# Gate, choice and dispatch of a mixture-of-experts layer in one pass, and the degree sums inside the first experts

**Profile.** How to read it: one execution, slowest core, us unless ns; L and a number is a source line. 1 busy time by engine, 2 the same in 40 slices (tenths; PEclk the granted TensorE clock), 3 DMA queues, 4 the chain that set the end, 5 groups by cost and what they waited for, 6 DMA issues and landing times. The chain is left out here.

```text
span 4649.2 us, 76917 instructions
## 1 busy us (share of the span) xinstructions
PE 3304.4 (71%) x18703; PEld 2534.2 (55%) x18704; DVE 2340.2 (50%) x5426; ACT 851.8 (18%) x2471; POOL 2424.5 (52%) x2307
## 2 busy tenths in 40 slices
PE   5487887878788847169970466666666699926999
PEld 4254554545454746159970244444444489925998
DVE  7677878778883669123334344444444361121222
ACT  0122333223331300023320000000000034402332
POOL 0277777777775559750017577777777500022111
PEclk9688999889899855589995677777777799967999
DMA  2655556664442650322226433333333431163111
GB/s 92 217 152 155 156 151 169 172 175 129 131 126 67 160 182 0 124 75 70 70 86 220 135 105 106 106 106 105 106 106 106 87 119 48 46 227 116 54 54 45
DMA packets 524342, 541.38 MB, mean 116 GB/s; under 512 B 188297, under 2 KB 438202, under 8 KB 523386
## 3 DMA queue, kind: packets, MB, share of 16 engines
q0 software_dynamic: 104784, 270.32, 20.2%
q1 hardware_dynamic: 254144, 146.49, 11.9%
q10 hardware_dynamic: 165226, 122.43, 8.8%
HBM read 407.47 MB, written 131.48 MB: 116 GB/s over the span
## 5 line engine op out<-in xcount | busy, mean ns | idle before, releaser
L1589 POOL DMA_INDIRECT e_rows<-xn,e_rec x832 | 920.4, 1106 | 444.2 <-issue 228.8
L1670 PE MATMUL e_pa<-e_rows,e_pick 128*128 x1928 | 712.1, 527 | 575.1 <-DVE e_pick L1614 555.1
L1589 POOL DMA_INDIRECT e_rows<-y,e_rec x868 | 822.5, 948 | 310.9 <-issue 226.0
L1670 PEld LDWEIGHTS e_pa<-e_rows,e_pick 128*128 128x128 f32 x1928 | 464.3, 260 | 822.5 <-issue 749.7
L1670 PE MATMUL e_pa<-e_msg,e_pick 128*128 128x256 f32 x1856 | 581.1, 440 | 217.7 <-DVE e_msg L1610 216.3
L1670 PEld LDWEIGHTS e_pa<-e_msg,e_pick 128*128 128x128 f32 x1856 | 345.5, 207 | 427.2 <-DVE e_msg L1610 259.9
L1614 DVE TENSOR_SCALAR e_pick<-node_ids,e_rec 128x128 f32 x964 | 294.9, 369 | 472.3 <-SPq L1545 241.0
L2217 PE MATMUL x_po<-w,x_ht 128*128 x1744 | 402.9, 379 | 0.0
L1362 ACT ACTIVATE so_pick_lo<-iota,so_minus_lo 128x128 bf16<-128x128 f32 x832 | 249.8, 387 | 623.7 <-PE so_py L1377 436.8
L1659 PE MATMUL e_pe<-w_edge,e_attr 64*128 64x256 f32 x1856 | 353.8, 461 | 2.1 <-DVE so_moved L913 2.1
L2217 PEld LDWEIGHTS x_po<-w,x_ht 128*128 128x128 f32 x1744 | 319.1, 190 | 36.8
(11 more groups left out here) (296 smaller groups left out, 4729.6 us busy)
## 6 DMA issues: line engine op xcount, KB each, us to landing
e_attr<-in_attr_pairs ACTq DMA_DIRECT2D x464, 64.0 KB
xs<-zeros ACTq DMA_DIRECT2D x28, 516.0 KB
x_x<-xs SPq DMA_DIRECT2D x56, 258.0 KB, 2.7
e_rows<-y,e_rec POOLq DMA_INDIRECT x868, 2.8
xs<-zeros ACTq DMA_DIRECT2D x53, 256.0 KB
x_x<-xs SPq DMA_DIRECT2D x106, 128.0 KB
ys<-x_y ACTq DMA_DIRECT2D x106, 128.0 KB
so_ids<-ids_src ACTq DMA_DIRECT2D x64, 208.0 KB
```

The lines of the kernel that those rows point to most:

```text
L1589: pool.indirect_dma_start(out=rows[:, u, k], out_offset=None, in_=table, in_offset=bass.IndirectOffsetOnAxis(ap=rb[:, u, k, row_word:row_w ...
L1670: last = nc.tensor.matmul(pa[u % 2][:, 0:D], pick[:, u % 2, k], moving, start=k == 0, stop=k == PAIR - 1)
```

**Old kernel.**

| | share of the span | instructions |
|---|---|---|
| PE (TensorE matmul) | 71% | 18703 |
| DVE (VectorE) | 50% | 5426 |
| POOL (GpSimd) | 52% | 2307 |
| ACT (ScalarE) | 18% | 2471 |
| DMA, whole span | mean 116 GB/s | 524342 packets |

**Task.**

```python
def _L0_ffn_ref(x, Wg, bg, W1, b1, W2, b2):
    gate_scores = x @ Wg + bg
    _, idx = jax.lax.top_k(gate_scores, 2)
    mask = jax.nn.one_hot(idx, 8, dtype=x.dtype).sum(axis=-2)
    ...
    h = jax.nn.gelu(jnp.einsum('td,edh->teh', xf, W1) + b1[None], approximate=False)
    y = jnp.einsum('teh,ehd->ted', h, W2) + b2[None]
    out = jnp.einsum('ted,te->td', y, mf)

def _L1_gnn_ref(h6_all, edge_index, edge_weight, W, b, W1, b1, W2, b2):
    ...
    deg = jax.ops.segment_sum(ew_sl, row_sl, num_segments=N)
    dinv = jnp.where(deg > 0, jax.lax.rsqrt(deg), 0.0)
    ...

def _L1_ffn_ref(x, W1, b1, Wg, bg, Wd, bd):
    H = jax.nn.gelu(xf @ W1 + b1, approximate=False)
    probs = jax.nn.softmax((H @ Wg + bg) / TEMP, axis=-1)
    assign = jnp.argmax(probs, axis=-1)
    for e in range(8):
        y = H @ Wd[e] + bd[e]
        out = out + jnp.where((assign == e)[:, None], probs[:, e:e + 1] * y, 0.0)

x = x + _L0_gnn_ref(_layernorm(x), edge_index, edge_attr_64, ...)
x = x + _L0_ffn_ref(_layernorm(x)[None], ...)[0]
x = x + _L1_gnn_ref(_layernorm(x), edge_index, edge_weight, ...)
x = x + _L1_ffn_ref(_layernorm(x)[None], ...)[0]
```

**Patch.**

`gate_pass`, `choose` and `dispatch` become one phase, `gate_dispatch`. Its DVE ranks the scores seven tiles at a time, one piece of the selection in each step of the gate's pipeline, and carries the counts per expert from group to group. Each expert has a region of its own of 50 tiles in `xs`, so a row's place is known without the totals; `experts` reads where each chunk starts from a table (`starts`). The rows go from the tile in SBUF that normalisation wrote to the scatter, with the address of their result in a column beside them. The blank slots behind each region's last row are written by eight small scatters, and the zero fill of the whole list is gone. The degree sums are cut into 106 steps of 8 columns (before: 52 of 16) and run inside the loop of the first `experts`. That phase now scatters its results by node, and `m0` loads them in order. Of the edge records' 32 groups of 7 scatters, 15 go out one scatter per chunk of the first `experts` and 3 beside `m0`; before, 10 ran beside the gate, 2 beside the choice and 6 beside the experts.

```diff
+REGION = CAP * P
+NULL = EXPERTS * CAP
+XS_ROWS = (NULL + 1) * P
+HELD = 4 * GROUP
...
+def gate_dispatch(c, name, x_in, mv, eps, ident, consts, wg, bg_row, top, chunks, xs, rows_id, expert, starts, w1=None, b1=None, beside=None):
...
+        rows = c.sb(ctx, name + "_rows", [P, HELD, top, width], FP32)
...
+            def select(g, piece):
...
+                if piece == 0:
+                    dve.wait_ge(kept, (g + 1) * GROUP)
+                    if whole:
+                        then(nc.vector.tensor_reduce(part[:, 0], s, AX.X, ALU.max))
+                        nc.vector.tensor_tensor(probs[:, 0], s, part[:, 0]..., ALU.subtract).then_inc(shifted, 1)
+                if piece == 1 and whole:
+                    dve.wait_ge(raised, g + 1)
...
+                if piece == 2:
+                    for j in range(E):
...
+                if piece == 3:
+                    then(nc.vector.reduce_sum(order[:], won[:].rearrange("p j t e -> p t e j"), AX.X))
+                    nc.vector.tensor_scalar(mask[:, 0:GROUP], order[:], float(top), None, ALU.is_lt).then_inc(masked, 1)
...
+                if piece == 4:
+                    dve.wait_ge(counted, g + 1)
...
+                    nc.vector.tensor_tensor(carry[:, g + 1], carry[:, g], counts[:, GROUP], ALU.add)
...
+                if piece == 5:
...
+                        nc.vector.tensor_copy(place[:, tiles, 1], most[:, 0])
+                        nc.vector.tensor_tensor(place[:, tiles, 0], most[:, 1], most[:, 0], ALU.subtract).then_inc(placed, 1)
...
+                g, piece = divmod(s - 4 - GROUP, GROUP)
+                if s >= 4 + GROUP and g < GROUPS and piece < PIECES_OF and s < TILES + 4:
+                    select(g, piece)
+            steps(body)
+            for piece in range(PIECES_OF):
+                select(GROUPS - 1, piece)
...
+        def _(act):
...
+                    last = nc.scalar.activation(rows[:, t % HELD, :, code], rows_id[:, t], ACT.Copy)
+                    if top > 1:
+                        last = nc.scalar.activation(rows[:, t % HELD, 1, 0:D], rows[:, t % HELD, 0, 0:D], ACT.Copy)
...
+        @block.gpsimd
+        def _(pool):
+            for g in range(GROUPS):
+                pool.wait_ge(addressed, (g + 1) * GROUP)
+                pool.sem_inc(passed, 1)
+                pool.wait_ge(placed, g + 1)
+                pool.sem_inc(passed, 1)
+                for t in range(g * GROUP, (g + 1) * GROUP):
+                    for k in range(top):
+                        pool.indirect_dma_start(out=xs, out_offset=bass.IndirectOffsetOnAxis(ap=place[:, t, k:k + 1], axis=0),
+                                                in_=rows[:, t % HELD, k], in_offset=None).then_inc(gone[g % 4], 16)
...
-        if n < len(self.zero_fill):
-            to, zeros = self.zero_fill[n]
-            act.dma_start(to, zeros).then_inc(self.filled, 16)
...
@@ experts @@
-                sp.dma_start(x[:, u], xs[bass.ds(n * P, P), :]).then_inc(loaded[u], 16)
+                first = sp.value_load(starts[0:1, bass.ds(n, 1)], min_val=0, max_val=NULL * P)
+                sp.dma_start(x[:, u], xs[bass.ds(first, P), :]).then_inc(loaded[u], 16)
...
+                if degrees is not None and runs(s - 1):
+                    degrees.tensor_slot(pe, s - 1, 1 - u)
...
-                    pool.tensor_copy(at[:, u], rows_at[:, bass.ds(n, 1)]).then_inc(staged, 1)
...
+                    pool.indirect_dma_start(out=ys, out_offset=bass.IndirectOffsetOnAxis(ap=rows_at[:, n:n + 1], axis=0),
                                             in_=y[:, u], in_offset=None).then_inc(stored[u], 16)
+                    if units is not None:
+                        units.step(pool, n)
...
+                if degrees is not None and runs(s):
+                    degrees.vector_slot(dve, s, u)
...
@@ program @@
-            gate_pass(c, "g0", rows["x1"], mv, eps, rows["xn1"], scores, ident, wg0, bg0,
-                      beside=lambda b: scatter.part(b, "g0", 10))
...
-            choose(c, "c0", scores, TOP0, CHUNKS0, consts, place0, expert, beside=while_choosing)
...
-                dispatch(c, "d0", rows["xn1"], place0, TOP0, xs[0], beside=while_dispatching)
-            experts(c, "x0", xs[0], ys[0], CHUNKS0, expert, ident, HID0, w1, None, w2, b2,
-                    beside=lambda b: scatter.part(b, "x0", SORTS))
+            gate_dispatch(c, "g0", rows["x1"], mv, eps, ident, consts, wg0, bg0, TOP0, CHUNKS0, xs[0], rows_id, expert, starts,
+                          beside=fetch.both)
+            degrees = Degrees(c, ctx_f, deg, dinv, dinv_row, ident, iota)
+            experts(c, "x0", xs[0], ys[0], CHUNKS0, expert, starts, ident, HID0, w1, None, w2, b2, slots=slots, degrees=degrees,
+                    units=Spread(scatter, "x0u", CHUNKS0 // UNITS))
...
-            rows_pass(c, "m0", rows["x1"], ys[0], place0, TOP0, x_out=rows["x2"], norm=(eps, dinv, rows["y2"], None, None, agg))
+            rows_pass(c, "m0", rows["x1"], in_order, None, TOP0, x_out=rows["x2"], norm=(eps, dinv, rows["y2"], None, None, agg), in_order=True,
+                      beside=lambda b: scatter.part(b, "m0", SORTS))
...
-            gate_pass(c, "g1", rows["x3"], mv, eps, rows["xn3"], scores, ident, wg, bg, w1, b1)
...
-            choose(c, "c1", scores, TOP1, CHUNKS1, consts, place, expert, prob, beside=fetch.start)
...
-            dispatch(c, "d1", rows["xn3"], place, TOP1, xs[1], beside=while_dispatching, rows_id=rows_code, x_rows=rows["x3"], prob=prob)
+            gate_dispatch(c, "g1", rows["x3"], mv, eps, ident, consts, wg, bg, TOP1, CHUNKS1, xs[1], rows_code, expert, starts, w1, b1,
+                          beside=fetch.both)
```

More of the change, by code:

```diff
@@ L74 @@
 CHUNKS1 = -(-((NODES_PAD * TOP1 + EXPERTS * (P - 1)) // P) // 2) * 2
+DEG_STEP = -(-COLS // CHUNKS0)
+DEG_COLS = CHUNKS0 * DEG_STEP
+DEG_TILE, DEG_NODE, DEG_WEIGHT, DEG_LEN = 0, 2 * DEG_COLS, 3 * DEG_COLS, 9 * DEG_COLS
 REC0 = 2
@@ L673, in gate_pass @@
         loaded = [c.sem(f"{name}_loaded{u}") for u in range(SLOT)]
-        stored = [c.sem(f"{name}_stored{u}") for u in range(SLOT)]
+        gone = [c.sem(f"{name}_gone{u}") for u in range(4)]
         root = c.sem(name + "_root")
@@ L685, in gate_pass, with own_rows, steps, body @@
             beside(block)
+        def own_rows(t):
+            return rows[:, t % HELD, 0, D:2 * D] if whole else x[:, t % SLOT]
+        def steps(body):
+            for t in range(TILES + 4 + PIECES_OF):
+                body(At(t, t % SLOT, None, TILES), t)
         @block.sync
         def _(sp):
-            def body(at):
+            def body(at, s):
                 if now := at(0):
                     t, v, i = now
-                    if old(t, SLOT):
+                    if whole and t >= HELD and t % GROUP == 0:
+                        sp.wait_ge(gone[t // GROUP % 4], (t // HELD) * per)
+                    if t >= SLOT:
@@ L693, in body @@
                         sp.wait_ge(normed, t - (SLOT - 1))
[L694 to L701, removed]
+                    sp.dma_start(own_rows(t), tile_rows(x_in, t)).then_inc(loaded[v], 16)
@@ L705, in _ @@
+            nc.vector.memset(blank[:], 0.0).then_inc(nulled, 1)
+            nc.vector.memset(mask[:], 0.0)
+            nc.vector.memset(won[:], 0.0)
+            nc.vector.memset(rows[:, :, :, code:], 0.0).then_inc(blanked, 1)
+            then(nc.vector.tensor_copy(carry[:, 0], consts["regions"][:]))
             dve.wait_ge(root, 1)
@@ L707, in _, with body @@
             dve.wait_ge(inverse, 1)
-            def body(at):
+            def body(at, s):
                 if now := at(1):
                     t, v, i = now
[L712 to L716, removed]
+                    dve.wait_ge(loaded[v], (t // SLOT) * 16 + 16)
+                    if t >= HELD and t % GROUP == 0:
+                        dve.wait_ge(gone[t // GROUP % 4], (t // HELD) * per)
+                    nc.vector.tensor_scalar(rows[:, t % HELD, 0, 0:D], own_rows(t), mv[:, t, 0:1], rs[:, t:t + 1],
                                             ALU.subtract, ALU.mult).then_inc(normed, 1)
@@ new lines, in _ @@
+            then(nc.vector.tensor_copy(n_f[:, 1], n_i[:, 1]))
+            nc.vector.tensor_scalar(n_f[:, 4], n_f[:, 1], -1.0, float(CAP), ALU.mult, ALU.add)
+            then(nc.vector.tensor_tensor_scan(n_f[:, 2], consts["ones"][:, 0:E], n_f[:, 1], 0.0, ALU.mult, ALU.add))
+            then(nc.vector.tensor_tensor(n_f[:, 3], n_f[:, 2], n_f[:, 1], ALU.subtract))
+            number = consts["iota"][0:1, 0:chunks]
+            for e in range(E):
+                nc.vector.tensor_scalar(ge[:, e], number, n_f[0:1, 3, e:e + 1], None, ALU.is_ge)
@@ new lines, in _ @@
+            then(nc.vector.tensor_scalar(ge[:, E], number, n_f[0:1, 2, E - 1:E], None, ALU.is_ge))
+            then(nc.vector.reduce_sum(ex[:, 0], ge[:, 0:E].rearrange("p e c -> p c e"), AX.X))
+            nc.vector.tensor_scalar(expert[:], ex[:, 0], -1.0, None, ALU.add)
```

(132 more changed lines are left out.)

454 lines of the change are left out of this document (158 added, 296 removed).

**Effect.** The edit saved 5.9% of the run time.

The changed kernel takes 4373.08 us, the median of 4 runs (4367.74 to 4375.77); the kernel before, on the same chip, takes 4648.64 us. The ratio is 0.9405, with a 95% interval of 0.9389 to 0.9421: 6% faster, some 275 us. The profiled execution has a span of 4369.3 us against 4649.2 us, 279.9 us less.

The account below looks back on a forecast made before the run. It took the phases to stand one behind the other with a different limit each. Its terms, 240 - 73 + 50 + 105 + 5 = 327 us less, minus a few us for one more load, gave 4325 us, range 4260 to 4410.

Parts of the forecast that it names:

- The held scatter: Layer 0's dispatch, 293 us before the change: one GpSimd scatter hangs for 144.78 us while the degree sums fill VectorE.
- Layer 0, gate to dispatch: First layer's gate and dispatch, paced by 98 + 8 scatters at 1.27 us: 180 instead of 421 us, 240 less.
- 45 us around them: Layer 0's gate and dispatch: some 45 us until the first group is chosen and the last scatter has landed.
- Layer 1: Gate keeps 213 us and hides most scatters; last selection, 7 + 8 scatters and starts table take some 30 us: 105 less.
- First experts: Layer 0's experts: degree sums add 60 to 80 us on TensorE, VectorE stays below at some 320 us: 73 us more.
- m0: m0 without gathers ends on DMA and VectorE: about 110 instead of 161 us, 50 less.
- The zero fill: Dropping the zero fill gives little, 5 us.
- The way to the slower side: First experts: scatters and degree sums block each other, 7 instead of 3.8 us a chunk, about 4660 us; slower 0.03.

**Why the prediction was right, and where its terms were off.**

The forecast was 4325 us, in a range of 4260 to 4410, and faster with a chance of 0.96. The kernel takes 4373 us, so side and range hold, and the centre is 48 us too low.

**The main cause of the 275 us.** A phase that GpSimd's scatters paced, partly while VectorE held them up, was unlocked. One scatter had taken 144.78 us while degree sums filled VectorE. With the degree sums alone moved into the first experts, the dispatch fell from 293 to 150 us, the experts grew from 403 to 465 us, and the kernel took 4573.9 instead of 4649.8 us. So this part gives 143 us and costs 62, and the kernel is 76 us faster by it. The rest, 200 us, is the other parts together. By the phases of the traces: 72 us from running the scatters of layer 0 under its gate, 53 us from the same in layer 1, 65 us from `m0`, and 16 us up to the first gate, most of it from the end of the zero fill, less 8 us more in the experts. No run takes the fused phases alone in or out; their 72 and 53 us are read from the phases' times.

**The held scatter was read rightly.** The prediction had it hang while the degree sums fill VectorE. It was released within 1 us of VectorE's last degree operation, while TensorE still worked at degree matmuls for another 1.4 us, and it took 0.98 us with no degree sums beside it. The Trainium skill says in "SBUF — State Buffer", section "Who interferes with whom", that VectorE and GpSimd share a pair of SBUF ports and that GpSimd can be starved of port time for writing a DMA's descriptors. By the same section `tensor_tensor` with both inputs in SBUF takes only the read side of the pair: it contends with GpSimd's reads, but was not seen to stall a DMA. Here the measurement differs in the last point: all three degree operations are `tensor_tensor` on bf16 data, back to back, and they held a scatter for 144.78 us. Whether the scatter waited for a read or a write, no run here shows.

**Layer 0, gate to dispatch: 240 us less forecast, 215 measured.** The forecast was 106 scatters at 1.27 us and 45 us around them. That was right for what it covered; with the rows' loads ahead of the weights' this part takes 174 us, against 180 forecast. The failing step took the first tile to be ready at once. The weights' loads stand ahead of the rows in SyncE's queue (24 us of issuing, 14 of them for one bias broadcast), and ScalarE waits for them before it computes the root. The first tile is normalised 33 us into the phase.

**Layer 1: 105 us less forecast, 53 measured.** This is the largest miss, and it has three parts. The late start again: the first tile is normalised 30 us into the phase, 28 us later than before the change. A gate that was forecast to keep its length and took 15 us longer, by the time from first tile to last score (275 to 290 us): the running counts of six of the seven groups put 96 more matrix passes, 12.6 us, on TensorE within it, and TensorE is busy for 289 of the 290 us. And an end of 39 us where 30 was forecast. Also, the stretch quoted for this gate, 3880 to 4093 us, began inside it; the gate starts at 3814 us. That left the difference unharmed, since the forecast kept the gate whole on both sides.

**Weights first, both layers.** Moving the two gates' weight loads behind the rows took 48 us off the kernel (4373.1 to 4325.6 us): 30 us in layer 0 and 20 in layer 1, where the gate gave back 5 of the 26 us that it began sooner, at a granted clock of 0.96 instead of 0.98. That the 48 us are as much as the whole error of the forecast is luck of the other terms: the first graph and `m0` gave some 26 us more than forecast, and the counts and the end in layer 1 took 24 back.

**First experts: 73 us more forecast, 70 measured, and the reason was half of it.** TensorE does set this phase; its busy time rose from 398 to 457 us, and from the first chunk's transposes to the last chunk's it is 447 instead of 389 us. That is 58 of the 70 us; the other 12 lie behind the last chunk's transposes (24.6 instead of 12.5 us), an end that the forecast did not have. But with the degree sums left out the changed kernel got only 27 us faster, and the phase still took 439 us. Under the full TensorE lay a second limit: a chunk's buffer could only be loaded again after VectorE had read the address column, late in its order of work. Reading it earlier took 21 us off the kernel without degree sums. The two limits overlap instead of adding up, so the single term came out right, by luck in part. With the degree sums in place an earlier read was not run; TensorE is at 100% there from 1894 to 2200 us, so it should bring little.

**m0: 50 us less forecast, 65 measured.** The direction was right, and of the two limits that were named, DMA and VectorE, it is DMA: VectorE is busy for 68 us. The term was set too carefully. Without the some 20 us up to the first edge gather, `m0` fell from 161 to 96 us where 110 was forecast. With loads alone put into the kernel before, `m0` up to the first edge gather took 115 us instead of 181. Its DMA engines are busy for 97% of the stretch. The DMA view of the kernel after (2255 to 2350 us, GB/s in 40 slices, then the sum) gives the rate, ahead of the sum of the kernel before (2417 to 2570 us):

```profile
GB/s 0 96 377 348 357 353 349 357 364 374 358 356 361 366 345 344 337 373 370 375 385 384 373 372 374 383 383 376 371 373 383 386 374 371 368 367 288 322 2 158
DMA packets 37885, 31.71 MB, mean 334 GB/s; under 512 B 1312, under 2 KB 37884, under 8 KB 37884
```

```profile
DMA packets 28259, 31.08 MB, mean 203 GB/s; under 512 B 1968, under 2 KB 25120, under 8 KB 28256
```

The Trainium skill, "DMA: Bandwidth & Descriptors", section "Specifications", states a limit of HBM for one core of about 358 GB/s. The mean of 334 GB/s lies below it, but the slices between the ends of the view carry up to 386 GB/s, so the trace does not show a cap at that figure. Whether the DMA engines or HBM set the rate, no run here separates.

**The zero fill: 5 us forecast, 9 to 16 measured.** The forecast took its 5 us from no row. The two profiled executions differ by 16 us up to the first gate; over all the kernels measured here, the last gather of the first aggregation starts some 9 us sooner without the fill. A fill put back into the changed kernel cost 23 us. The aggregation has its DMA engines busy for 49% without the fill and 60% with the one put back, so their idle share was no proof of room. Some 16 us of the cost lie in the gathers themselves (1113 instead of 1093 ns each, over 820 of them), and 9 us more in GpSimd's waits for the records' loads; why the writes lengthen them, no run here shows.

**The way to the slower side did not happen.** It had scatters and degree sums block each other in the experts at 7 us a chunk, for about 4660 us in all. That sum was wrong: its 340 us stand in place of the 73 us of the forecast and not on top of them, which gives some 4590 us, still faster than before. The chunk takes 4.2 us. The degree operations come in pieces of 1.8 us with other work and idle time of VectorE between them, and a scatter takes 0.97 us on average for the rows and 1.12 us for the edge records. Without the degree sums the rows' scatter was no quicker (1.29 us).

**What to carry to other kernels.**

When phases are merged, list what each engine's queue holds ahead of the first useful transfer: here two prefetches cost 48 us at the head of a pipeline. An engine that waits for a neighbour's operations can be held for a whole series of them that runs without a gap; the same work in short pieces with gaps between did not hold it here. And when a phase is near two limits, take one away alone before crediting it with the time: the degree sums were worth 62 us in one version of the experts and 34 in the other.

**What the runs showed of the hardware.**

- GpSimd's indirect DMA was held for 144.78 us by `tensor_tensor` operations of 0.57 to 1.40 us on VectorE, back to back on bf16 data in SBUF: not just for the one that was running, but for 147 of the series of 156. In the experts, bursts of three such operations (0.36, 0.69 and 0.81 us) left its mean at 0.97 us.
- Issuing one broadcast of a bias of 8 x 256 values to 128 partitions took SyncE 14.1 us in layer 0 and 18.7 us in layer 1, while the load of layer 1's 8 MB of weights was issued in 0.4 us.
- Writes of 28 MB beside an aggregation with its DMA engines busy for 49% made it take 1227 instead of 1205 us from its first gather to its last.
